# Expert weights as two tables, of which one is cast in DRAM, and another order of the attention's work

**Profiler page.** How to read it: one execution, slowest core, us unless ns; L and a number is a source line. 1 busy time by engine, 2 the same in 40 slices (tenths; PEclk the granted TensorE clock), 3 DMA queues, 4 the chain that set the end, 5 groups by cost and what they waited for, 6 DMA issues and landing times.

```text
span 3294.6 us, 53852 instructions; the slowest of 8 cores (3206.4 to 3294.6 us)
## 1 busy us (share of the span) xinstructions
PE 2316.1 (70%) x17482; PEld 1334.7 (41%) x17482; DVE 1410.1 (43%) x3150; ACT 934.2 (28%) x1648; POOL 1190.5 (36%) x1192
## 2 busy tenths in 40 slices
PE   3558777887788785542796625668899889988541
PEld 3235444554455452221242313335556555555210
DVE  6723333332333336774222424533444444433677
ACT  2123332333333330110122312023444434433100
POOL 1033343334434436552000000024445544443775
PEclk8779889998899897775898766889999999999876
DMA  9379799789888978689999997988887887787999
GB/s 228 40 173 211 197 221 216 202 198 207 199 202 209 216 184 278 213 242 204 109 110 118 113 122 109 109 202 268 259 275 256 252 242 259 244 218 225 295 315 308
DMA packets 213240, 679.16 MB, mean 206 GB/s; under 512 B 70351, under 2 KB 70927, under 8 KB 193648
## 3 DMA queue, kind: packets, MB, share of 16 engines
q0 software_dynamic: 144160, 449.33, 67.8%
q1 hardware_dynamic: 68816, 226.38, 17.9%
HBM read 1061.80 MB, written 284.43 MB: 409 GB/s over the span
## 4 chain that ended last, share of the span: by engine, by line
PE 38%; DMA 32%; issue 11%; DVE 10%; another core or an unknown queue 4%; POOL 2%; ACT 2%; DVEq 0%; SPq 0%; ACTq 0%; POOLq 0%
PE p L525 33%; DMA y_dram<-arena 12%; DMA arena<-w,widx 7%; DMA arena<-y_dram,sidx 6%; PE p L539 4%; DMA arena<-u_dram,tidx 4%; DMA arena<-wbf,widx 3%; DVE arena L1034 2%; POOL arena L500 2%; DVE st L855 2%; DVE arena L998 1%; DVE x_sb L1044 1%; DVE arena L1001 1%; ACT uT L760 1%
## 5 line engine op out<-in xcount | busy, mean ns | idle before, releaser
L525 PE MATMUL p<-arena 128*128 128x128 bf16 (+5 forms) x10392 | 1369.5, 288 | 393.5 <-DVE arena L1034 112.9
L525 PEld LDWEIGHTS p<-arena 128*128 128x128 bf16 (+2 forms) x10392 | 792.6, 103 | 960.9 <-issue 577.7
L1034 DVE TENSOR_SCALAR arena<-p,wsc 128x512 f32<-128x512 f32 x764 | 538.4, 746 | 854.6 <-DMA y_dram<-arena 536.2
L476 POOL DMA_INDIRECT arena<-u_dram,tidx x382 | 383.6, 1004 | 972.2 <-issue 350.2
L525 PE MATMUL p<-uT,arena 128*128 128x512 bf16 x2048 | 512.4, 400 | 26.9 <-ACT arena L778 25.4
L539 PE MATMUL p<-cbf_sb,arena 128*128 128x128 bf16 x3440 | 300.3, 239 | 319.0 <-DVE arena L882 237.7
L793 ACT ACTIVATE arena<-p,b1sel 128x128 bf16<-128x128 f32 x764 | 238.6, 363 | 985.6 <-PE p L525 879.2
L785 ACT COPY arena<-p 128x1024 bf16<-128x1024 bf16 x382 | 386.5, 1012 | 159.2 <-PE p L539 57.2
L500 POOL DMA_INDIRECT arena<-y_dram,sidx x256 | 329.5, 1287 | 209.6 <-DVE x_sb L1044 99.0
L539 PEld LDWEIGHTS p<-cbf_sb,arena 128*128 128x128 bf16 x3440 | 241.7, 108 | 336.2 <-issue 335.6
L1044 DVE TENSOR_TENSOR x_sb<-arena,x_sb 128x1024 f32<-128x1024 f32 x256 | 313.2, 1226 | 135.8 <-DMA arena<-y_dram,sidx 105.2
(11 more groups left out here) (103 smaller groups left out, 693.0 us busy)
## 6 DMA issues: line engine op xcount, KB each, us to landing
y_dram<-arena SPq DMA_DIRECT2D x382, 512.0 KB
wbf<-w POOLq DMA_DIRECT2D x32, 2048.0 KB, 142.6
arena<-sw POOLq DMA_DIRECT2D x128, 256.0 KB
x_sb<-x SPq DMA_DIRECT2D x4, 2048.0 KB, 20.7
u_dram<-arena SPq DMA_DIRECT2D x32, 256.0 KB, 14.5
out<-x_sb SPq DMA_DIRECT2D x16, 512.0 KB
arena<-u_dram,tidx POOLq DMA_INDIRECT x382
arena<-y_dram,sidx POOLq DMA_INDIRECT x256
```

What stands on the lines that cost most here:

```text
L476: e.indirect_dma_start(out=xg[n % 3].bitcast(I32), out_offset=None, in_=u_dram, in_offset=bass.IndirectOffsetOnAxis(ap=tidx[:, j:j + 1].bi ...
L525: return e.matmul(out=out, lhsT=lhsT, rhs=rhs, start=start, stop=stop, skip_group_check=True)
L1034: e.tensor_scalar(out=yt[n % 2][:, dc * 512:dc * 512 + 512], in0=p01[:, dc * 512:dc * 512 + 512], scalar1=wsc[:, n % 4:n % 4 + 1], scalar2 ...
```

**Timings so far.**

| | before |
|---|---|
| median of 3 runs | 3296.01 us (3277.86 to 3393.9) |
| profiled execution | 3296.24 us, span of its slowest core 3294.6 us |
| busy PE, DVE, POOL, ACT | 2316.1, 1410.1, 1190.5, 934.2 us |
| DMA | 679.16 MB, mean 206 GB/s |
| chain that ended last | PE 38%, DMA 32%, issue 11%, DVE 10% |

**Task.**

```python
def ffn(x, router_w, router_b, w1, b1, w2, b2, sw1, sb1, sw2, sb2):
    # 64 experts of hidden size 256, 8 per token; 2 shared ones of hidden size 2048
    probs = softmax(xf @ router_w + router_b)
    tw, ti = top_k(probs, 8)
    tw = tw / sum(tw)
    for each expert e:
        h = silu(xf @ w1[e] + b1[e]) @ w2[e] + b2[e]
        routed += sum(where(ti == e, tw, 0)) * h
    shared = sum over both of silu(xf @ sw1 + sb1) @ sw2 + sb2
    return routed + shared

def attn(x, Wq, bq, Wk, bk, Wv, bv):
    q, k, v = softmax(x @ Wq + bq), softmax(x @ Wk + bk), x @ Wv + bv
    kl = k.reshape(B, 64, S // 64, D).mean(axis=2)
    mid = (kl @ k^T) @ (k * v)
    return (q @ kl^T) @ mid

x = x + 0.5 * ffn(layernorm(x))
x = x + attn(layernorm(x))
x = x + 0.5 * ffn(layernorm(x))     # the same weights again
```

**Change tried.** The weights `w` become two tables, `w1` and `w2`. Only `w1` is cast in DRAM, in 16 casts of the same 4 MB of source as each of the 32 before; `w2` is gathered as float32 in both FFNs. WG becomes WG1, which waits for the slot's last M1, and WG2, which waits for its last M2; M1 waits for the first and M2 for the second. Of the casts, 2 stand in the first route as before, 5 (before 12) ahead of the K pass, 9 (before 10) ahead of the V pass, none (before 8) in the second route. In the Q pass the statistics (BN) follow each output tile; normalising (LNN) and transposing (LNA) are spread over later steps, and LOG and TOP come later. KL follows K by two steps, not one. Some float32 constants are dropped.

```diff
-    casts = [("CAST", i) for i in range(32)]
+    casts = [("CAST", i) for i in range(16)]
...
-        cast(2 if f == 0 else 8)
+        cast(2 if f == 0 else 0)
...
-        plan.extend(("WG", f, j) for j in range(NST))
+        plan.extend((k, f, j) for j in range(NST) for k in ("WG1", "WG2"))
...
             plan.append(("M1", f, s))
+            if s + NST < NTL:
+                plan.append(("WG1", f, s + NST))
...
             plan.append(("M2", f, s))
             if s + NST < NTL:
-                plan.append(("WG", f, s + NST))
+                plan.append(("WG2", f, s + NST))
...
-        cast(12)
-        for t in range(NT + 1):
+        cast(5)
+        for t in range(NT + 2):
             if t < NT:
                 plan.append(("K", t))
-            if t >= 1:
-                plan.append(("KL", t - 1))
+            if t >= 2:
+                plan.append(("KL", t - 2))
         plan.append(("WQ",))
-        cast(10)
+        cast(9)
...
+        norm = {4 * g + 7 + i: 4 * g + i for g in range(3) for i in range(4)}
         for t in range(NT + 3):
+            if t in norm:
+                if norm[t] % 4 == 0:
+                    plan.append(("LNR", 2, norm[t] // 4))
+                plan.append(("LNN", 2, norm[t]))
             if t < NT:
                 plan.append(("Q", t))
+            if t in norm:
+                plan.append(("LNA", 2, norm[t]))
...
             if t >= 3:
                 plan.append(("O", t - 3))
+                plan.append(("BN", t - 3))
                 if (t - 3) % 4 == 3:
-                    g = (t - 3) // 4
-                    plan.extend([("LNS", 2, g), ("LNR", 2, g)])
-                    plan.extend(("LNA", 2, a) for a in range(4 * g, 4 * g + 4))
-                    plan.append(("LOG", 1, g))
-                    plan.append(("TOP", 1, g))
+                    plan.append(("LNS", 2, (t - 3) // 4))
+            if t >= 11 and t % 4 == 3:
+                plan.append(("TOP", 1, (t - 11) // 4))
+            if t >= 10 and t % 4 == 2:
+                plan.append(("LOG", 1, (t - 10) // 4))
+        plan.append(("LNR", 2, 3))
+        for a in range(12, 16):
+            plan.extend([("LNN", 2, a), ("LNA", 2, a)])
+        plan.extend([("TOP", 1, 2), ("LOG", 1, 3), ("TOP", 1, 3)])
...
                 elif k == "CAST":
-                    r = it[1] * 256
-                    e.dma_start(out=wbf[r:r + 256, :], in_=w_in[r:r + 256, :]).then_inc(d_cast, 16)
+                    r = it[1] * 512
+                    e.dma_start(out=wbf[r:r + 512, :].rearrange("r (a b) -> (r a) b", b=1024),
+                                in_=w1_in[r:r + 512, :].rearrange("r (a b) -> (r a) b", b=1024)).then_inc(d_cast, 16)
...
+                    e.indirect_dma_start(out=ws[j % NST][:, 0:2048], out_offset=None, in_=wbf if f == 1 else w1_in,
...
+                    e.indirect_dma_start(out=ws[j % NST][:, 2048:4096], out_offset=None, in_=w2_in,
```

More of the change, by code:

```diff
@@ L39 @@
 NCG = 10
-C_I192, C_I64, C_KV, C_TOKV, C_IOP, C_AP4, C_F32 = 0, 192, 256, 272, 288, 289, 293
+C_KV, C_TOKV, C_IOP, C_AP4, C_F32 = 0, 16, 32, 33, 37
 C_ID, C_LTRI, C_ONE, C_128, C_SU, C_TU, C_BF = 0, 128, 256, 384, 512, 576, 640
@@ L106, in lna @@
             def lna(g):
-                return [("LNR", 0, g)] + [("LNA", 0, t) for t in range(4 * g, 4 * g + 4)]
+                return [("LNR", 0, g)] + [(k, 0, t) for t in range(4 * g, 4 * g + 4) for k in ("LNN", "LNA")]
             plan.extend([("LNS", 0, 0), ("LNS", 0, 1)] + lna(0))
@@ L162, in ffn @@
                 plan.extend([("LNS", 1, g), ("LNR", 1, g)])
-                plan.extend(("LNA", 1, t) for t in range(4 * g, 4 * g + 4))
+                plan.extend((k, 1, t) for t in range(4 * g, 4 * g + 4) for k in ("LNN", "LNA"))
     def attention():
-        cast(12)
-        for t in range(NT + 1):
+        cast(5)
+        for t in range(NT + 2):
             if t < NT:
                 plan.append(("K", t))
-            if t >= 1:
-                plan.append(("KL", t - 1))
+            if t >= 2:
+                plan.append(("KL", t - 2))
         plan.append(("WQ",))
-        cast(10)
+        cast(9)
         plan.append(("KLE",))
@@ L222, in build_nc @@
     rb_in = din("rb", (1, E))
-    w_in = din("w", (E * 128, NDK * H + 2 * D))
+    w1_in = din("w1", (E * 128, NDK * H))
+    w2_in = din("w2", (E * 128, 2 * D))
     b1_in = din("b1", (E, H))
@@ L231, in build_nc @@
     x_out = nc.dram_tensor("out", [S, D], F32, kind="ExternalOutput").ap()
-    wbf = nc.dram_tensor("wbf", [E * 128, NDK * H + 2 * D], BF16, kind="Internal").ap()
+    wbf = nc.dram_tensor("wbf", [E * 128, NDK * H], BF16, kind="Internal").ap()
     u_dram = nc.dram_tensor("u_dram", [S, UW // 2], I32, kind="Internal").ap()
@@ L311, in build_nc @@
     k2s = [view(HTO + 512 + 128 * i, 128, F16) for i in range(2)]
-    apr = [view(MO + 8 * i, 8, F16) for i in range(2)]
+    apr = [view(MO + 8 * i, 8, F16) for i in range(3)]
     p01 = stack.enter_context(nc.psum_tensor("p01", [128, 1024], F32))
@@ L327, in build_nc @@
     d_xg = [sem(f"d_xg{i}") for i in range(3)]
-    d_w = [sem(f"d_w{i}") for i in range(NST)]
+    d_w1 = [sem(f"d_w1{i}") for i in range(NST)]
+    d_w2 = [sem(f"d_w2{i}") for i in range(NST)]
     d_y = [sem(f"d_y{i}") for i in range(2)]
@@ L407, in _ @@
                                     in_=xs[:, g * 4:g * 4 + 4, :]).then_inc(d_x[g], 16)
-                elif k == "LNA" and it[1] != 1:
+                elif k == "LNN" and it[1] != 1:
                     a = it[1] * NT + it[2]
@@ L478, in _ @@
                                          bounds_check=top_u, oob_is_err=False).then_inc(d_xg[n % 3], 16)
-                elif k == "WG":
+                elif k == "WG1":
                     f, j = it[1:]
@@ L485, in _ @@
                         if f == 1:
-                            e.wait_ge(d_cast, 16 * 32)
+                            e.wait_ge(d_cast, 16 * 16)
+                    if j >= NST:
+                        e.wait_ge(pe_m1, n - NST + 1)
+                    e.indirect_dma_start(out=ws[j % NST][:, 0:2048], out_offset=None, in_=wbf if f == 1 else w1_in,
+                                         in_offset=bass.IndirectOffsetOnAxis(ap=widx[:, j:j + 1].bitcast(U32), axis=0),
+                                         bounds_check=top_w, oob_is_err=False).then_inc(d_w1[j % NST], 16)
+                elif k == "WG2":
+                    f, j = it[1:]
+                    n = f * NTL + j
                     if j >= NST:
                         e.wait_ge(pe_m2, 2 * (n - NST + 1))
-                    e.indirect_dma_start(out=ws[j % NST], out_offset=None, in_=wbf if f == 1 else w_in,
+                    e.indirect_dma_start(out=ws[j % NST][:, 2048:4096], out_offset=None, in_=w2_in,
                                          in_offset=bass.IndirectOffsetOnAxis(ap=widx[:, j:j + 1].bitcast(U32), axis=0),
-                                         bounds_check=top_w, oob_is_err=False).then_inc(d_w[j % NST], 16)
+                                         bounds_check=top_w, oob_is_err=False).then_inc(d_w2[j % NST], 16)
                 elif k == "CG":
@@ L651, in _ @@
                         e.wait_ge(act_h, n)
-                    e.wait_ge(d_w[j % NST], 16 * (j // NST + 1 + f * ((NTL + NST - 1 - j % NST) // NST)))
+                    e.wait_ge(d_w1[j % NST], 16 * (j // NST + 1 + f * ((NTL + NST - 1 - j % NST) // NST)))
                     for hk in range(2):
@@ L661, in _ @@
                     e.wait_ge(act_h, n + 1)
+                    e.wait_ge(d_w2[j % NST], 16 * (j // NST + 1 + f * ((NTL + NST - 1 - j % NST) // NST)))
                     for dc in range(2):
@@ L680, in _ @@
                     for dk in range(NDK):
-                        ins = mm(p7[:, dk * 64 + 4 * t:dk * 64 + 4 * t + 4], kn[t][:, dk * 128:dk * 128 + 128], apr[t % 2], True, True)
+                        ins = mm(p7[:, dk * 64 + 4 * t:dk * 64 + 4 * t + 4], kn[t][:, dk * 128:dk * 128 + 128], apr[t % 3], True, True)
                     ins.then_inc(pe_kl, 1)
@@ L838, in _ @@
         def _(e):
-            i192, i64 = cf32[:, C_I192:C_I192 + 192], cf32[:, C_I64:C_I64 + 64]
             i128h, i192h = cf16[:, C_I128H:C_I128H + 128], cf16[:, C_I192H:C_I192H + 192]
@@ L850, in _ @@
                         e.wait_ge(dve_cb, 32 * g + 32)
-                    else:
-                        e.wait_ge(dve_o, 4 * g + 4)
-                    for t in range(4 * g, 4 * g + 4):
+                    for t in range(4 * g, 4 * g + 4 if ln < 2 else 4 * g):
                         for h in range(2):
                             ins = e.bn_stats(out=st[:, (t % 4) * 12 + h * 6:(t % 4) * 12 + h * 6 + 6], in_=xt(t, h))
-                    ins.then_inc(v_, 1)
-                    own += 1
+                    if ln < 2:
+                        ins.then_inc(v_, 1)
+                        own += 1
                     e.wait_ge(v_, own)
@@ L871, in _ @@
                     e.wait_ge(v_, own)
-                elif k == "LNA":
```

(28 more changed lines are left out.)

**After the run.** Slower: a run takes 3.2% more time than it did.

The changed kernel took 3446.35 us (median of 4 runs, 3375.2 to 3897.59) against 3343.08 us of the kernel before (median of 4, 3277.86 to 3393.9 in the same comparison). The ratio is 1.0321, 95% interval 1.0166 to 1.0477 (3375.2 to 3413.51 us against 3277.86 and 3296.01): slower, and whether by more than 2% is not settled.

The account below looks back on a forecast made before the run. The prediction took TensorE together with the DMA engines to bound both expert loops, and a serial chain the attention between them. It summed 3296 - 155 - 30 + 35 to about 3145 us, range 3070 to 3225 us.

Parts of the forecast that it names:

- GpSimd issues 382 gathers more, off the path: Second FFN: the 382 more gathers issued by GpSimd were taken to be off the path, with no time in the sum.
- In both expert loops the kernel is held by TensorE together with the DMA engines: Expert loops: first FFN's took 1015 us with DMA engines 0.87 busy, second's 847 us at 0.82.
- The attention: Between the expert loops: fewer casts ahead of loads and stored rows, reordered layer norm, later landmark product; together about 155 us less.
- the new order of the layer norm: Attention: TensorE stands still three times for a layer norm group, about 20 us each; other work there, 55 us less.
- The first FFN: First expert loop: TensorE waited 104.9 us for expert weights; asking for the first half earlier takes 30 us off.
- The second FFN: Second expert loop: float32 second table costs 95 us of DMA time, of which 35 us comes as longer loop.
- 150 us of idle DMA time: Second expert loop: DMA engines had some 150 us idle, so only 35 of the 95 us would lengthen it.
- The way named for the other side: DMA truly limits the second loop: all 95 us return, gathers and issues cost as much again in both loops; near 3310 us.

**Why the prediction was wrong.**

The forecast was 3145 us, 151 us under the time of before; the kernel became 3% slower (ratio 1.0321, 1.0166 to 1.0477).

**The main cause.** The change issues 382 weight gathers more per execution, and with them the semaphore updates of the cores of one die arrive late. On those cores the time from the end of a tile's first product to its SiLU rose from 0.2 to 0.5 us to 1.1 to 1.6 us (to 3 us on two cores; this execution took 3897.59 us), against 0.16 us on the other die, and the time counts the slowest core. With 382 gathers added to the kernel before that fetch no row at all, it went from 3260.6 us (mean; 3243.64 to 3288.54) to 3479.13 and 3517.94 us; in the first of these one die's cores took 3379 to 3478 us, with delays of 1.1 to 1.7 us, and the other's 3220 to 3259 us, with 0.15. With one gather a tile put back in the first FFN alone, the changed kernel fell from a ratio of 1.032 to 1.010 (the intervals overlap by a little), the delay in that FFN's loop fell to 0.2 to 0.5 us, and stayed at 1.4 to 1.8 us in the other.

**The step that failed: "GpSimd issues 382 gathers more, off the path", with nothing for it in the sum.** GpSimd's own time is off the path: with the empty gathers it was busy for 587 us in the second expert loop on a core that took 830 us for it, as before. But I costed a gather by its engine and its bytes, and neither is what it costs here. The rows of before already held the sign, in the trace though not on its page: its slower die, cores 4 to 7, had SiLU delays of 0.24 to 0.48 us where cores 0 to 3 had 0.15.

**"In both expert loops the kernel is held by TensorE together with the DMA engines".** This fits the cores without late updates, 0 to 3 before and 4 to 7 after, called undisturbed here (in the second loop of the changed kernel TensorE was busy for 774 of 922 us and the DMA engines 0.88). On the other die, in the second loop with the empty gathers, both were less used than before (DMA 0.67 busy, TensorE 801 of 1019 us): what held it was neither.

**The attention: 155 us less forecast, 119 us measured (675 to 556 us).** The mechanism was right and the sum too large. It was also split wrongly: I gave 55 us to the new order of the layer norm. Done alone, with all casts kept, the order gave some 20 us there, and the whole kernel a ratio of 0.9973 (0.9926 to 1.002), no gain clear of noise, as the wait for the query weights behind 12 casts grew to 63.3 us. With fewer casts as well (556 us), or with the same order and none (553 to 562 us on most cores), the gain comes.

**The first FFN: 30 us less forecast, 16 us measured (1043 to 1027 us, undisturbed cores).** The forecast rested on TensorE's waits for weights, 104.9 us. They did go; 141.3 us of waits for gathered token rows stand in their place (25.4 us on core 1 before), with DMA engines as full as before (0.90 busy).

**The second FFN: 35 us more forecast, 90 us measured (832 to 922 us, undisturbed cores).** The DMA engines' 95 us for the float32 second table, worked out from the two loops, was close; that 150 us of idle DMA time would take up most of it was not. The engines went from 0.83 to 0.88 busy and the loop grew nonetheless: TensorE's waits for gathered token rows rose from 6.3 us (core 1 before) to 107.7 us (core 5 after). That bursts of weights hold up the rows behind them would explain it and is not shown. With the second table cast too, two cores without delays took 831 and 844 us, so the loss there is the float32 table's. With both tables gathered as float32 in one gather a tile the loop took 1009 to 1061 us, 177 to 229 us more than 832, where the forecast had put the DMA time of both at 190 us at most.

The three terms together, 119 and 16 less and 90 more, give 45 us less; the undisturbed cores show 50 (3228 to 3178 us). By these cores the change is a gain of about 1.5% without the late updates, and not the 4.6% that was forecast. The way named for the other side, at 3310 us, was that all 95 us of DMA time come back and small gathers and more issues cost as much again. The first half came true on the undisturbed cores; the second named the gathers but not how they cost, which was by late updates on one die.

**Equal counts, unlike effect.** An empty gather leaves 16 completions of 4 bytes in the trace (6112 more than before, 382 x 16), and so does a small direct store issued by SyncE; yet 382 of the stores gave a ratio of 1.0028 (0.992 to 1.0135) and 382 of the gathers 1.073. That all 16 engines post an increment each for a DMA from GpSimd, whatever its shape, is what the Trainium skill says ("DMA: Bandwidth & Descriptors", section "Why a DMA increments its semaphore by 16 and not by 1"), and the trace agrees. The Trainium skill also says, on the same page under "SWDGE vs HWDGE vs iDMA", that GpSimd's DMAs have their descriptors built by software and put in rings in SBUF, while SyncE's are made in hardware; that this is the reason for the difference no run here shows.

Open: by which path a gather delays another engine's updates, whether it is the lookup of rows or GpSimd's queue, and why it strikes one die. Which die goes with the chip in these runs: on one chip it was cores 0 to 3 in all 8 executions with gathers added (two a tile with both tables cast, or empty ones), as in all 5 of the changed kernel, and on another cores 4 to 7 in all 4 of the changed kernel with one gather a tile put back in the first FFN. Every time here is of an execution whose cores were recorded, and the delayed cores lose records; whether the recording has a part in the delay is not tested. GpSimd's new wait for the first product wasn't taken away alone; the empty gathers show the effect without it.

**What to carry to other kernels.**

Count gathers, not only their bytes and their issuing engine's time: splitting one gather in two to shorten a wait can cost more than the wait, and the cost may show on one die only. Look at each core's span first, and where an engine waits for "remote" or an unknown queue, compare the end of the instruction that it needs with the time at which the wait ends, on a core of the other die. Time the parts of a bundled change one by one: here a gain of 119 us in the attention stood hidden behind the weights' loss.

**What was not expected of the hardware.**

- TensorE's semaphore updates can come up to several us after the matmul, several at once: 4.5, 3.8 and 1.5 us late, all within 0.2 us of each other.
- The lateness comes by die. In the kernel before it is at most 0.5 us on average, on the die whose cores took 3258 us as a mean against 3228 us on the other; with two weight gathers a tile it is 1 to 3 us.
- It follows the gathers of the moment: in one execution 0.2 to 0.5 us in the loop with one weight gather a tile, 1.4 to 1.8 us in the loop with two.
- Many update records of the delayed cores are missing from the trace (core 1 of the changed kernel has 14509 of 31904 DMA completions, 16 for each of 1994 DMAs, core 5 has 31654), which fits that the page says "remote" there and for core 5 names TensorE. The delays above are taken from instruction records, of which the 764 SiLU are there on every core.
